# One engine for all scaling of feed-forward weight pieces, a sixth staging place, and a new order of work

### What is the reference?

```
xn = layernorm(x)                                    # x: (8, 512, 512) f32
q, k, v = split(xn @ w_qkv.T)                        # 16 heads of 32
q, k = [t * cos(theta * pos), t * sin(theta * pos)]  # so 64 wide
per chunk of 128 tokens:                             # lightning attention
    o = (q k^T * diag_decay) v + (q * q_decay) state
    state = block_decay * state + (k * k_decay)^T v
s = y @ w_proj.T
ffn: gate = gelu(qdot(xn, w_gating[0])); up = qdot(xn, w_gating[1])
     g = silu(qdot(gate * up, w_linear))             # qdot: both sides cast to fp8 e4m3, bf16 out
out = x + s * g                                      # hidden size 2048
```

### Which lines change?

The ring gets a sixth place, the gate and up buffers shrink from six to four each, and xin, xn, gate and up move in SBUF to make the space. GpSimd scales all 24 gating and linear pieces, and ScalarE and VectorE scale none. Warm-up matmuls before the four transposes become 17, 4, 1 and 2 in place of 15, 2, 1 and 1. All five lists get a new order: w_qkv's q pieces and the first gating piece are loaded ahead of the v pieces, and TensorE begins with ffn.0 and q.0 in place of v.0.

```diff
--- before.py
+++ after.py
@@ -30,8 +30,8 @@
 HT = HIDDEN // P
 LK = 2
 PIECE = 2 * KB * P
-RING = 5
-GU_RING = 6
+RING = 6
+GU_RING = 4
 EPS = 1e-5
 F8 = 2.0 ** -8
 RND16 = 1.5 * 2.0 ** 30
@@ -49,42 +49,42 @@
 
 ORDER = {
     "sp": (
-        "xload.0 identload.0 xload.1 xload.2 xload.3 load.204 load.205 load.0 load.1 load.200 load.100 "
-        "load.202 load.203 decload.0 maskload.0 load.2 load.3 load.4 load.5 load.6 load.201 load.101 load.7 "
-        "load.102 load.103 load.8 load.9 load.300 load.10 load.11 load.104 load.12 load.105 load.106 load.13 "
-        "load.14 load.301 load.15 load.107 store.0 store.1 store.2 store.3 "
+        "xload.0 identload.0 xload.1 xload.2 xload.3 load.200 load.0 load.1 load.100 load.202 load.2 load.201 "
+        "decload.0 maskload.0 load.3 load.204 load.101 load.4 load.5 load.203 load.6 load.7 load.8 load.102 "
+        "load.205 load.103 load.9 load.104 load.10 load.11 load.300 load.12 load.105 load.13 load.106 "
+        "load.301 load.107 load.14 load.15 store.0 store.1 store.2 store.3 "
     ),
     "pe": (
-        "warm.0 xt.0 warm.1 xt.1 warm.2 xt.2 warm.3 v.0 xt.3 v.1 ffn.0 q.0 k.0 ffn.1 k.1 ffn.2 q.1 ffn.3 k.2 "
-        "ffn.4 v.2 ffn.5 k.3 ffn.6 q.2 ffn.7 q.3 ffn.8 v.3 ffn.9 score.0 kt.0 ffn.10 kt.1 ffn.11 kv.0 new.0 "
-        "ffn.12 kt.2 score.1 kt.3 old.1 ffn.13 kv.1 new.1 score.2 kt.4 ffn.14 kt.5 ffn.15 score.3 kv.2 old.2 "
-        "lin.0 new.2 lin.1 old.3 proj.0 new.3 proj.1 lin.2 proj.2 lin.3 proj.3 "
+        "warm.0 xt.0 warm.1 xt.1 warm.2 xt.2 warm.3 xt.3 ffn.0 q.0 ffn.1 q.1 k.0 q.2 ffn.2 q.3 ffn.3 k.1 "
+        "ffn.4 k.2 ffn.5 k.3 ffn.6 v.0 ffn.7 v.1 ffn.8 v.2 ffn.9 v.3 ffn.10 kt.0 score.0 ffn.11 kt.1 ffn.12 "
+        "kv.0 ffn.13 kt.2 score.1 new.0 kt.3 ffn.14 old.1 ffn.15 kv.1 score.2 kt.4 new.1 kt.5 lin.0 old.2 "
+        "score.3 new.2 lin.1 kv.2 proj.0 lin.2 proj.1 old.3 proj.2 new.3 lin.3 proj.3 "
     ),
     "act": (
-        "tables.0 xh.0 x8.0 w_high.204 w_high.205 xh.1 x8.1 scale.0 x8.2 xh.2 vtok.0 w_high.200 xh.3 x8.3 "
-        "scale.100 vtok.1 w_high.202 gate.0 up.0 gelu.0 w_high.203 scale.2 scale.3 gate.1 up.1 gelu.1 scale.4 "
-        "scale.5 gate.2 scale.6 gelu.2 up.2 w_high.201 scale.101 gate.3 gelu.3 up.3 scale.102 gate.4 "
-        "scale.103 up.4 gelu.4 scale.9 gate.5 vtok.2 up.5 gelu.5 scale.10 gate.6 gelu.6 up.6 scale.104 gate.7 "
-        "gelu.7 up.7 gate.8 gelu.8 up.8 vtok.3 w_high.300 gate.9 up.9 gelu.9 ktok.0 gate.10 gelu.10 up.10 "
-        "ktok.1 scale.106 gate.11 up.11 gelu.11 yhi.0 scale.14 gate.12 ktok.2 gelu.12 up.12 w_high.301 "
-        "scale.15 ktok.3 scale.107 gate.13 gelu.13 up.13 yhi.1 ktok.4 gate.14 gelu.14 up.14 ktok.5 gate.15 "
-        "gelu.15 up.15 ffnev.0 tanh.0 yhi.2 ffnev.1 tanh.1 yhi.3 ffnev.2 tanh.2 ffnev.3 tanh.3 "
+        "tables.0 xh.0 w_high.200 x8.0 xh.1 x8.1 xh.2 x8.2 x8.3 xh.3 gate.0 gelu.0 w_high.202 up.0 w_high.201 "
+        "gate.1 up.1 gelu.1 w_high.204 gate.2 gelu.2 up.2 w_high.203 gate.3 gelu.3 up.3 gate.4 gelu.4 up.4 "
+        "w_high.205 gate.5 gelu.5 up.5 gate.6 gelu.6 up.6 vtok.0 gate.7 gelu.7 up.7 vtok.1 gate.8 gelu.8 up.8 "
+        "vtok.2 gate.9 gelu.9 up.9 vtok.3 w_high.300 gate.10 up.10 w_high.301 gelu.10 ktok.0 gate.11 gelu.11 "
+        "up.11 ktok.1 gate.12 gelu.12 up.12 gate.13 gelu.13 up.13 ktok.2 yhi.0 ktok.3 gate.14 gelu.14 up.14 "
+        "gate.15 gelu.15 up.15 ktok.4 yhi.1 ktok.5 ffnev.0 tanh.0 yhi.2 ffnev.1 tanh.1 ffnev.2 tanh.2 yhi.3 "
+        "ffnev.3 tanh.3 "
     ),
     "dve": (
-        "bn.0 angles.0 norm.0 bn.1 bn.2 bn.3 norm.1 xl.0 norm.2 w_low.204 norm.3 w_low.205 xl.1 round.0 "
-        "scale.1 xl.2 round.1 w_low.200 xl.3 round.100 w_low.202 decay.0 mul.0 rotk.0 cast.0 round.2 act.0 "
-        "rotq.0 w_low.203 mul.1 round.4 cast.1 rotk.1 act.1 round.5 round.3 round.6 mul.2 cast.2 act.2 "
-        "w_low.201 rotq.1 round.101 scale.7 mul.3 round.7 cast.3 rotk.2 act.3 round.102 round.103 scale.8 "
-        "mul.4 round.8 cast.4 act.4 round.9 mul.5 cast.5 act.5 rotk.3 scale.11 round.10 round.11 mul.6 cast.6 "
-        "act.6 round.104 scale.12 rotq.2 round.12 mul.7 cast.7 act.7 rotq.3 mul.8 cast.8 act.8 w_low.300 "
-        "mul.9 st.0 cast.9 st.1 act.9 scale.105 st.2 round.105 st.3 mul.10 cast.10 round.106 act.10 scale.13 "
-        "upd.0 round.13 state.0 round.14 ylo.0 mul.11 st.4 mul.12 st.5 cast.11 st.6 act.11 st.7 w_low.301 "
-        "round.107 cast.12 upd.1 round.15 state.1 st.8 act.12 st.9 mul.13 st.10 cast.13 st.11 mul.14 act.13 "
-        "cast.14 ylo.1 act.14 mul.15 cast.15 act.15 upd.2 state.2 st.12 gated.0 st.13 ylo.2 st.14 st.15 "
-        "gated.1 out.0 ylo.3 out.1 gated.2 out.2 gated.3 out.3 "
+        "bn.0 angles.0 bn.1 norm.0 bn.2 norm.1 bn.3 norm.2 w_low.200 norm.3 xl.0 round.0 xl.1 round.1 xl.2 "
+        "xl.3 round.100 w_low.202 round.2 mul.0 w_low.201 mul.1 decay.0 round.3 rotq.0 cast.0 rotq.1 act.0 "
+        "cast.1 w_low.204 round.4 rotk.0 round.5 mul.2 w_low.203 rotq.2 round.6 rotq.3 mul.3 act.1 round.7 "
+        "round.8 cast.2 rotk.1 cast.3 mul.4 round.101 cast.4 act.2 rotk.2 round.103 act.3 w_low.205 mul.5 "
+        "round.9 round.102 round.104 rotk.3 round.10 act.4 mul.6 cast.5 round.11 act.5 cast.6 act.6 round.12 "
+        "mul.7 cast.7 act.7 round.105 round.13 mul.8 round.106 cast.8 act.8 mul.9 cast.9 act.9 w_low.300 "
+        "w_low.301 mul.10 st.0 cast.10 st.1 act.10 mul.11 st.2 cast.11 upd.0 st.3 state.0 round.14 mul.12 "
+        "act.11 cast.12 mul.13 round.15 act.12 st.4 ylo.0 cast.13 round.107 st.5 act.13 st.6 mul.14 st.7 "
+        "cast.14 act.14 upd.1 state.1 mul.15 cast.15 act.15 st.8 ylo.1 st.9 st.10 st.11 gated.0 st.12 ylo.2 "
+        "st.13 st.14 st.15 upd.2 state.2 gated.1 out.0 gated.2 out.1 out.2 ylo.3 gated.3 out.3 "
     ),
     "pool": (
-        "rstd.0 rstd.1 rstd.2 rstd.3 "
+        "rstd.0 rstd.1 rstd.2 rstd.3 scale.0 scale.1 scale.100 scale.2 scale.3 scale.101 scale.4 scale.5 "
+        "scale.6 scale.7 scale.8 scale.102 scale.103 scale.9 scale.104 scale.10 scale.11 scale.12 scale.105 "
+        "scale.13 scale.106 scale.107 scale.14 scale.15 "
     ),
 }
 
@@ -97,12 +97,11 @@
 FFN_LOADS = [n for n in LOADS if n < QKV]
 JOBS = [s for s in steps("pe") if s[0] in ("q", "k", "v")]
 BANKS = 6
-SCALED_BY_DVE = [n for kind, n in steps("dve") if kind == "scale"]
-SCALED_BY_ACT = [n for kind, n in steps("act") if kind == "scale"]
+SCALED = [n for kind, n in steps("pool") if kind == "scale"]
 ROUNDED = [n for kind, n in steps("dve") if kind == "round"]
 LOW_DONE = [n for kind, n in steps("dve") if kind == "w_low"]
 ROTATED = [s for s in steps("dve") if s[0] in ("rotq", "rotk")]
-WARM = (15, 2, 1, 1, 0)
+WARM = (17, 4, 1, 2, 0)
 
 STATE_BEFORE = (0, 3, 7)
 STATE_DONE = (2, 6, 10)
@@ -149,10 +148,10 @@
         wl8 = at(80, "wl8", [P, HT, DIM], F16)
         wg8 = at(96, "wg8", [P, HT, 2, KB, P], F16)
         ring = at(128, "ring", [P, RING, PIECE], F32)
-        xin = at(148, "xin", [P, C, DIM], F32)
-        xn = at(156, "xn", [P, C, DIM], F32)
-        gate = at(156, "gate", [P, GU_RING, T], BF16)
-        up = at(162, "up", [P, GU_RING, T], BF16)
+        xin = at(152, "xin", [P, C, DIM], F32)
+        xn = at(160, "xn", [P, C, DIM], F32)
+        gate = at(160, "gate", [P, GU_RING, T], BF16)
+        up = at(164, "up", [P, GU_RING, T], BF16)
         q_rot = at(168, "q_rot", [P, G, 2, T], F32)
         k_rot = at(184, "k_rot", [P, G, 2, T], F32)
         pos = at(184, "pos", [P, CH + 1], I32)
@@ -202,7 +201,7 @@
         xh_ready, xl_ready, x8_ready = sem("xh_ready"), sem("xl_ready"), sem("x8_ready")
         wh_ready = [sem(f"wh_ready{n}") for n in range(6)]
         wp_hi_ready, low_ready = sem("wp_hi_ready"), sem("low_ready")
-        act_scaled, dve_scaled, piece_ready = sem("act_scaled"), sem("dve_scaled"), sem("piece_ready")
+        piece_scaled, piece_ready = sem("piece_scaled"), sem("piece_ready")
         job_done = [sem(f"job_done{b}") for b in range(BANKS)]
         job_free = [sem(f"job_free{b}") for b in range(BANKS)]
 
@@ -235,9 +234,7 @@
 
         def scaled(n):
 
-            if n in SCALED_BY_DVE:
-                return dve_scaled, SCALED_BY_DVE.index(n) + 1
-            return act_scaled, SCALED_BY_ACT.index(n) + 1
+            return piece_scaled, SCALED.index(n) + 1
 
         def released(n):
 
@@ -326,6 +323,10 @@
                     nc.gpsimd.tensor_scalar(var_eps[:, n:n + 1], mv[:, n, 1:2], EPS, None, ALU.add).then_inc(ln_eps, 1)
                     pool.wait_ge(ln_eps, n + 1)
                     nc.gpsimd.tensor_tensor(rstd[:, n:n + 1], var_eps[:, n:n + 1], expo[:, :], ALU.pow).then_inc(ln_rstd, 1)
+                if kind == "scale":
+                    slot, count = slot_of(n)
+                    pool.wait_ge(piece_in[slot], count)
+                    nc.gpsimd.tensor_scalar(piece_of(n), ring[:, slot, :], F8, None, ALU.mult).then_inc(piece_scaled, 1)
 
 
         @block.scalar
@@ -360,10 +361,6 @@
                             act.wait_ge(job_done[bank], before + 1)
```

(8 more changed lines are left out.)

### What does the profiler show before the change?

How to read it: one execution, slowest core, us unless ns; L and a number is a source line. 1 busy time by engine, 2 the same in 40 slices (tenths; PEclk the granted TensorE clock), 3 DMA queues, 4 the chain that set the end, 5 groups by cost and what they waited for, 6 DMA issues and landing times.

```text
span 138.3 us, 2955 instructions; the slowest of 8 cores (129.1 to 138.3 us)
## 1 busy us (share of the span) xinstructions
PE 124.1 (90%) x1223; PEld 81.9 (59%) x1223; DVE 86.5 (63%) x188; ACT 71.2 (52%) x108; POOL 4.0 (3%) x14
## 2 busy tenths in 40 slices
PE   6935899999959999999999959999999999999960
PEld 2312776867626656746775638777684577756660
DVE  0896926699819953679558893969861662424160
ACT  4065939979259288385477968464800430112300
POOL 1242000000000000000000000000000000000000
PEclk9998579999999999999999996899999999999995
DMA  4999979981599999930019993000000000220211
GB/s 101 165 219 360 357 210 250 319 288 53 135 334 310 274 271 243 270 136 5 0 19 359 249 314 130 5 0 7 0 5 5 0 5 0 76 76 0 76 42 39
DMA packets 6781, 19.73 MB, mean 143 GB/s; under 512 B 1008, under 2 KB 1520, under 8 KB 6768
## 3 DMA queue, kind: packets, MB, share of 16 engines
q1 hardware_dynamic: 6480, 19.53, 47.4%
q10 hardware_dynamic: 288, 0.00, 0.1%
HBM read 18.49 MB, written 1.05 MB: 141 GB/s over the span
## 4 chain that ended last, share of the span: by engine, by line
PE 56%; DMA 27%; ACT 6%; issue 3%; SPq 2%; DVE 1%
DMA ring<-in_w_gating 12%; DMA ring<-in_w_linear 8%; PE s_ps L711 8%; PE s_ps L637 7%; DMA ring<-in_w_qkv 6%; PE gate_ps L624 6%; PE up_ps L624 6%; PE up_ps L697 5%; PE gate_ps L697 5%; PE y_ps L672 5%; PE y_ps L612 4%; PE y_ps L684 3%; PE kv_ps L653 3%; ACT wh L361 2%; PE s_ps L597 2%
## 5 line engine op out<-in xcount | busy, mean ns | idle before, releaser
L624 PE MATMUL up_ps<-x,wg 128*128 128x512 fp8e4 x64 | 16.5, 380 | 2.0 <-ACT up L392 1.9
L624 PE MATMUL gate_ps<-x,wg 128*128 128x512 fp8e4 x64 | 16.5, 381 | 0.2 <-ACT gate L392 0.2
L366 ACT ACTIVATE wg<-ring 128x1024 f16<-128x1024 f32 x10 | 10.6, 1057 | 9.5 <-DMA ring<-in_w_gating 9.4
L497 DVE TENSOR_TENSOR st<-s_ps,mask 128x512 int32<-128x512 int32 x16 | 10.9, 686 | 6.9 <-PE y_ps L684 4.2
L624 PEld LDWEIGHTS up_ps<-x,wg 128*128 128x128 f16 x64 | 6.0, 98 | 10.2 <-ACT up L392 3.8
L392 ACT ACTIVATE gate<-gate_ps 128x512 bf16<-128x512 f32 x16 | 9.4, 588 | 4.5 <-PE gate_ps L624 2.8
L637 PE MATMUL s_ps<-q_rot,k_rot 32*128 32x128 f32 x256 | 9.4, 288 | 1.6 <-issue 1.6
L469 DVE TENSOR_TENSOR wl<-ring,wh 128x1024 fp32r<-128x1024 f32 x6 | 7.3, 1222 | 5.1 <-ACT wh L361 5.1
L395 ACT ACTIVATE gate<-gate 128x512 bf16<-128x512 bf16 x16 | 10.1, 630 | 0.3
L637 PEld LDWEIGHTS s_ps<-q_rot,k_rot 32*128 32x128 f32 x256 | 8.3, 194 | 3.0 <-issue 3.0
L624 PEld LDWEIGHTS gate_ps<-x,wg 128*128 128x128 f16 x64 | 5.3, 98 | 7.2 <-issue 3.3
(11 more groups left out here) (117 smaller groups left out, 228.2 us busy)
## 6 DMA issues: line engine op xcount, KB each, us to landing
ring<-in_w_gating SPq DMA_DIRECT2D x16, 512.0 KB, 8.6
ring<-in_w_linear SPq DMA_DIRECT2D x8, 512.0 KB, 7.8
ring<-in_w_qkv SPq DMA_DIRECT2D x6, 512.0 KB, 8.6
xin<-in_x SPq DMA_DIRECT2D x4, 256.0 KB, 5.6
ring<-in_w_proj SPq DMA_DIRECT2D x2, 512.0 KB, 10.0
out<-res SPq DMA_DIRECT2D x3, 256.0 KB, 2.0
qdec<-in_qdec SPq DMA_DIRECT2D x1, 256.0 KB, 7.8
kdec<-in_kdec SPq DMA_DIRECT2D x1, 256.0 KB, 9.6
```

Of the source, the lines that this page charges most:

```text
L366: nc.scalar.activation(piece_of(n), ring[:, slot, :], ACT.Copy, scale=F8).then_inc(act_scaled, 1)
L497: nc.vector.tensor_tensor(st[:, :, g, :].bitcast(I32), s_ps[:, :, g * CH:(g + 1) * CH].bitcast(I32), mask[:, :].rearrange("p (b i) -> p b ...
L624: ins = nc.tensor.matmul(ps[:, :], wg8[:, n, i, kb, :], x8[:, :, kb, :], start=kb == 0, stop=kb == KB - 1)
```

### How long did it take before?

| | before |
|---|---|
| time, median of 2 runs | 141.16 us (140.85 to 141.48) |
| the profiled execution's own time | 140.06 us |
| span of its slowest core (5) | 138.3 us |
| spans of cores 0 to 7 | 137.0, 133.5, 131.0, 136.0, 137.2, 138.3, 134.9, 129.1 us |
| mean granted TensorE clock of cores 0 to 7 | 0.975, 0.998, 0.991, 0.958, 0.975, 0.952, 0.961, 1.000 |
| busy on core 5: TensorE, VectorE, ScalarE, GpSimd | 124.1, 86.5, 71.2, 4.0 us |
| HBM read, written | 18.49, 1.05 MB |
| from issue to landing of a gating piece, median | 8.6 us |

### Did it help?

The edit cost 4.2% of the run time.

The changed kernel takes 1.0425 times the time of the kernel before, 95% interval 1.0296 to 1.0554: 4% slower. The comparison leaves out the executions that a lower clock on one die or another disturbance made longer; those compared took 143.4 to 145.2 us after and 138.5 to 141.5 us before.

What follows compares the result with a forecast made beforehand. TensorE was taken to bound the kernel; about half of 7.2 us of waits and low clock returning (-3.9) and a later start (+1.0) gave -2.9, so 138.3 us, 8 times in 10 between 133.8 and 143.8.

Steps and rivals of the forecast that it cites:

- 17 scalings off ScalarE and 7 off VectorE relieve both: Evictions: 17 scalings of 1.06 us leave ScalarE and 7 of 0.69 us leave VectorE, so evictions come on time.
- the strongest way to the other side: GpSimd and VectorE contend for SBUF, scalings take 3 us or more, pieces come late: about 145 us; slower by over 2%: 0.15.
- GpSimd takes 1.1 to 2.5 us for a piece: Scaling on GpSimd: estimated from the other engines' rows at 1.1 to 2.5 us a piece, 26 to 60 us for 24.
- the 80 us in which pieces arrive: Loading of pieces: GpSimd's 24 scalings, put at 26 to 60 us, fit into the 80 us over which pieces arrive.
- The first product starts 1 us later: Start: ffn.0 needs all four token blocks and a scaled, rounded piece, so the first product starts about 1 us later, +1.0.
- Half of the 7.2 us of waits and low clock comes back, -3.9 us: TensorE, slowest core: 2.6 us lower clock, 2.6 us score step, 1.95 us ScalarE wait; about half returns, -3.9 us.
- The two holes named: TensorE: 1.55 us hole in a score step and 1.95 us waiting for ScalarE to empty the up bank.
- TensorE bounds the kernel: Slowest core: TensorE has work almost without a gap from 14.2 us to the end; the change removes none of it.

Runs made afterwards that it cites:

- both kernels profiled there: Changed kernel with scalings back on ScalarE and VectorE: plus 24 unread GpSimd scalings, 1.0742 times the kernel before; or with fourth block's normalization moved ahead, 1.0323.
- the same side work on GpSimd: 24 GpSimd scalings into an unread tile, added to the changed kernel with scalings back on ScalarE and VectorE: 1.0742 times the kernel before, 1.0549 on another chip.

### Why was the prediction wrong?

The prediction was 138.3 us, 2% faster than before; the kernel is 4.25% slower (1.0296 to 1.0554), 143.4 to 145.2 us in the runs compared. Of the 6.3 points between the two, 3.4 go with GpSimd's scalings; the rest, some 2.8, is a gain from the new order that didn't come.

**The main cause of the measured outcome.** GpSimd does the scalings, and while it does, VectorE is held up. With all 24 scalings given back to ScalarE and VectorE and the rest of the change kept, the kernel took 1.0075 times the time of before; with GpSimd then doing 24 such scalings that nobody waits for, it took 1.0549 times, and the changed kernel 1.0344 times, all three on one chip. VectorE's busy time on the slowest core was 86.3, 107.2 and 98.8 us in them. VectorE is on the way of every feed-forward piece (rounding) and of the state, so TensorE waits for it: up to the first transposes of the keys, at 73 us, scalings that nobody waits for cost as much (2.3 to 2.6 us) as the real ones (2.1 to 2.6 us). That GpSimd's scalings cause the loss is shown; how it divides between VectorE's hold-ups and the pieces that come late because each takes GpSimd 2.77 us is not.

**The step that failed: 17 scalings off ScalarE and 7 off VectorE relieve both.** ScalarE's part held, 71.2 to 56.2 us busy. VectorE's didn't: 4.8 us of work left it and its other work grew by 19.3 us, as a rounding of 0.421 us became 0.965 us in the mean, with single ones of 0.41 and 1.25 us. The contention of GpSimd and VectorE for SBUF stood in the prediction as the strongest way to the other side, at about 145 us, which is where the time ended; slower by over 2% was given 0.15, and none of it was in the sum, which is the term that was missing. The time came out, but for a form that was only half right: it spoke of a scaling of 3 us or more and of late pieces in the first 60 us, but GpSimd's scaling stays at 2.77 us in the median and it is VectorE's instructions that get longer, and the longest wait for a piece came at 92 us.

**GpSimd takes 1.1 to 2.5 us for a piece.** It takes 2.77 us, outside the estimate, four times VectorE's 0.69 us. The Trainium skill, "GPSIMD Engine Reference", section 3.1 "Elementwise — side-by-side cycle accounting", gives a best case of about 1.8 cycles an element at 1.2 GHz; an estimate by it would be 1.5 us for 1,024 elements, and the measured 2.77 us decides. The 67 us were said to fit into the 80 us in which pieces arrive. In the sum they did, but at the end they didn't: three pieces in series kept TensorE waiting 3.72 us for gating piece 14 on the slowest core, 2.05 us or less on the others. With those three on ScalarE the kernel took 1.021 times the time of before (1.0104 to 1.0315), some 2 points of the 4.25. How much of that is the series itself and how much the hold-ups of VectorE in the same stretch was not separated.

**The first product starts 1 us later.** The first product started at 14.2 us before, in the median of the eight cores, and starts at 17.8 us now, 3.6 us later. Piece 0 is scaled in 2.8 us and rounded in 1.25 us, and the fourth transpose stands behind the split of a q piece on VectorE, which stands behind that piece's landing. With the scalings given back the median was 16.9 us in one profile and 15.3 us in another, so 1.1 to 2.7 us later: the predicted 1 us is at the lower end of what the order alone costs.

**Half of the 7.2 us of waits and low clock comes back, -3.9 us.** Half of 7.2 would be 3.6, so the sum took a little more than it said. Even without GpSimd nothing came back: with the scalings given back the kernel is 0.8% slower than before (1.0016 to 1.0146). TensorE then waits on every core, in two profiles, 2.45 us for the state's update and 1.85 us for the low part of y; the kernel before has no wait over 0.5 us for either. On the slowest core of one of them it waits another 2.06 and 2.64 us for ScalarE's evictions, 9.0 us in all. The step took holes seen in one execution as something that another order gives back, and the new order opened others. Of the warm-ups, the smaller buffers and the orders none was timed alone, so what makes up the 0.8% stays open.

**Right, and not.** The two holes named are gone (the 1.95 us wait for ScalarE and the 1.55 us in the scores), and larger gaps bring the lower clock: after the 3.72 us the mean over 10 us was 0.66. That TensorE bounds the kernel holds for before, where 56% of the chain of waits is its own work. In the changed kernel it is 35%, with 21% VectorE, 19% GpSimd and 16% landings of data.

### What carries over to other kernels?

GpSimd isn't a free engine beside a VectorE that works within SBUF. Before elementwise work goes to it, count VectorE's instructions that would overlap it: here 67 us of GpSimd work took 4.8 us from VectorE and put 19 us on it. That the price is there can be measured before any order is rebuilt, by running the work on GpSimd into a tile that nobody reads. Its size is that of the moments at which the work runs: here it cost 4.7% where the real work cost 2.7%, as it also ran in the stretch ahead of the state's update.

An idle engine helps most in the stage where the others wait. Near the end ScalarE stood idle for 4.5 us ahead of the eviction of gating step 14, and three scalings put there were worth some 2 points.

### What did the runs show of the hardware that was not expected?

- VectorE's rounding of 128x1024 16-bit values in SBUF takes 0.41 us, or up to 1.28 us beside GpSimd; the 128x512 cast 0.28 or up to 1.14 us, a 128x1024 scaling 0.69 or up to 1.52 us. What is added is at most about 0.85 us in these, whatever the instruction's own length, and often nothing: of 24 roundings 15 had nearly all of it and eight none.
- The other way round little is seen: GpSimd's scaling took 2.76 us at the least and 2.77 us in the median, with single ones up to 3.39 us on the core read.
- On one chip the granted clock was 0.81 to 0.86 from 30 to 40 us on all eight cores, in both kernels profiled there; in the same stretch on another chip it was 1.00 on all eight, with the same side work on GpSimd and without it. The matmuls of a v job at 55.6 us, in a stretch at 0.83, took 3.15 us there and 2.74 us in the kernel before at 1.00. What of the chip or the run brings it is open.
